# A four-layer graph network on eight cores: value loads put behind the threshold loads, the head of the attention moved into the stage before it, graph 0 in f32, and written-out orders for the first graphs

**Profiler page.** One profiled execution on the slowest core, in us unless ns is written; L12 is line 12 of the kernel. 1 busy time (PEld: TensorE's weight loads), 2 busy tenths in 40 slices (PEclk: granted clock), 3 DMA queues, 4 the chain that ended last, 5 costly groups with the idle time before them and its releaser, 6 DMA issues. The chain is left out here.

```text
span 996.6 us, 15145 instructions; the slowest of 8 cores (987.9 to 996.6 us)
## 1 busy us (share of the span) xinstructions
PE 885.3 (89%) x5779; PEld 548.2 (55%) x5779; DVE 811.1 (81%) x1232; ACT 678.4 (68%) x807; POOL 255.1 (26%) x135
## 2 busy tenths in 40 slices
PE   2899994584499999999999999999949999999987
PEld 2799993463144444444444444444525656767876
DVE  4777755798879999999999999999768855869742
ACT  3899991693876888888889888888454252544530
POOL 1111110000324334243433333334211022414220
PEclk9999997555699999999999999999969999999989
DMA  8488833745266766787877777866230001212001
GB/s 225 138 255 260 286 128 105 220 167 153 85 185 207 213 225 212 246 282 221 268 257 234 240 240 232 262 207 220 82 107 11 22 1 64 85 38 90 2 22 65
DMA packets 59354, 163.48 MB, mean 164 GB/s; under 512 B 5272, under 2 KB 28432, under 8 KB 55184
## 3 DMA queue, kind: packets, MB, share of 16 engines
q1 hardware_dynamic: 56688, 158.31, 48.8%
q0 software_dynamic: 2592, 4.20, 2.6%
HBM read 147.61 MB, written 19.07 MB: 167 GB/s over the span
## 5 line engine op out<-in xcount | busy, mean ns | idle before, releaser
L893 PE MATMUL c_p_u<-c_masked,wh 128*128 128x512 f32 x896 | 395.9, 596 | 10.7 <-DVE c_masked L1045 10.5
L893 PEld LDWEIGHTS c_p_u<-c_masked,wh 128*128 128x128 f32 x896 | 168.2, 191 | 211.7 <-issue 197.0
L961 ACT ACTIVATE c_prob<-c_y,exp_bias,bend_sign 128x1024 f32<-128x1024 f32 x128 | 155.6, 1236 | 60.5 <-DVE c_y L1032 45.8
L1045 DVE TENSOR_TENSOR c_masked<-c_prob,adjr 128x1024 f32<-128x1024 f32 x128 | 177.5, 1418 | 4.1 <-PE c_p_u L893 2.9
L850 POOL TENSOR_TENSOR c_acc<-c_acc,c_prob 128x1024 f32<-128x1024 f32 x48 | 116.7, 2432 | 226.2 <-DVE c_acc L850 177.3
L1032 DVE SCALAR_TENSOR_TENSOR c_y<-c_p_e,line_scale,c_y 128x1024 f32<-128x1024 f32 x128 | 157.8, 1273 | 3.6 <-ACT c_y L943 3.6
L943 ACT ACTIVATE c_y<-eb,relu_bias,relu_scale 128x1024 f32<-128x1024 f32 x128 | 153.1, 1233 | 1.1
L282 PE MATMUL a_pw<-a_wt_hi,a_hth 128*128 128x256 f16 x256 | 70.9, 277 | 4.7 <-DVE a_htl L185 2.5
L229 ACT ACTIVATE a_h<-a_xin,a_shift,a_rstd 128x256 f32<-128x256 f32 x128 | 66.1, 600 | 12.9 <-DVE a_shift L179 12.9
L282 PE MATMUL a_pw<-a_wt_hi,a_htl 128*128 128x256 f16 x256 | 71.0, 277 | 0.0
L282 PE MATMUL a_pw<-a_wt_lo,a_hth 128*128 128x256 f16 x256 | 71.0, 277 | 0.0
(11 more groups left out here) (387 smaller groups left out, 1617.2 us busy)
## 6 DMA issues: line engine op xcount, KB each, us to landing
adjr<-in_adj_t SPq DMA_DIRECT2D x128, 512.0 KB, 5.8
a_xin<-in_x SPq DMA_DIRECT2D x16, 1024.0 KB, 8.9
wh_dram<-a_wh SPq DMA_DIRECT2D x16, 1024.0 KB, 10.6
wh<-wh_dram SPq DMA_DIRECT2D x16, 1024.0 KB, 7.1
b_tb<-tau_dram SPq DMA_DIRECT2D x16, 512.0 KB, 5.1
eb<-e_dram SPq DMA_DIRECT2D x16, 512.0 KB, 7.1
adjr<-in_adj SPq DMA_DIRECT2D x16, 512.0 KB, 3.9
c_rinv_all<-z_dram SPq DMA_DIRECT2D x15, 512.0 KB, 4.9
```

The costliest lines, as they stand in the source:

```text
L893: mm = e.matmul(p_u[:, o, half(h)], w, p, start=(t == 0 and n < 2), stop=(t == T - 1 and n >= len(terms) - 2), skip_group_check=True)
L961: e.activation(prob[:, g % PR, :], y[:, g % YR, :], ACT.Exp, bias=shift[:, t, b:b + 1], scale=sg[:, t:t + 1]).then_inc(exp_done, 1)
L1045: e.tensor_tensor(masked[:, g % MR, :], prob[:, g % PR, :], adjr[:, g % ADJ, :], ALU.mult).then_inc(mask_done, 1)
```

**Starting point.**

| before | |
|---|---|
| time, median of 3 runs | 997.68 us (996.77 to 1003.62) |
| the profiled execution | 998.35 us, span 996.6 us on its slowest core, core 3 |
| spans of the 8 cores | 987.9 to 996.6 us |
| TensorE busy | 885.3 us (89%) |
| VectorE busy | 811.1 us (81%) |
| ScalarE busy | 678.4 us (68%) |
| GpSimd busy | 255.1 us (26%) |

**Task.**

```python
h  = relu(layernorm(x))
Wh = einsum('bnf,of->bno', h, W)
ei, ej = Wh @ a1, Wh @ a2
att = ei[:, :, None] + ej[:, None, :]        # 1024 x 1024 for each graph
att = bn(att, g1, b1)                        # over all graphs, one gain for each column j
att = where(att >= 0, att, 0.2 * att)
att = bn(att, g2, b2)
att = softmax(att, axis=2) * adj
x = x + elu(bn(einsum('bij,bjo->bio', att, Wh), g3, b3))
# layers 1 to 3: three more graph layers (mlp, attention over similarities, convolution)
```

**Modification.**

- **The value loads.** The two loads of 1 MB each of the value rows of graphs 0 and 1 (`load_wh`) were issued behind the threshold load of the fourth graph, with twelve threshold loads still to come. They are now issued behind the last one, `wh` 0 behind the first e and the first adjacency tile, `wh` 1 last. The store of e goes one threshold load earlier.
- **The head of the attention.** The placing of e in PSUM, the first three Relus and the first `logits` are issued in the tables stage, before its barrier; they wait for `bends_ready` and `rises_ready`, which VectorE raises at the two tables they read. The buffers `c_y` and `c_p_e` and three semaphores are shared by the two stages for that.
- **Graph 0 in f32.** Tile 1 of graph 0 is no longer split: `high` and `low` leave it out, its product is an f32 one, and the nodes stage stores graph 0's rows of that tile in f32 (one ScalarE copy where there were a copy and a VectorE subtraction for each group).
- **Written orders.** TensorE's order for graphs 0 and 1, and ScalarE's and VectorE's up to graph 2, are written out call by call; behind them the loops go on as before. `first_centre` moves out of the loop. A call for a piece that is done already, such as a Relu of tiles 0 to 2, returns without an instruction.
- **Buffers.** `ecol`, `fcol` and `C` now live to the end of the kernel, and a 128x128 buffer of layers 1 to 3 lies over `C`.

```diff
@@ -191,6 +191,9 @@
             def wh_low(b, g):
                 e.wait_ge(high_done, b * len(LOW) + LOW.index(g) + 1)
+                if b == 0:
+                    e.sem_inc(low_done, 1)
+                    return
                 parts, whole = tiles_of(whs, b, g, True)
                 e.tensor_tensor(parts[:, :, 1, :], whole, parts[:, :, 0, :], ALU.subtract).then_inc(low_done, 1)
@@ -244,8 +247,8 @@
                     plain, whole = tiles_of(wh, b, g, False)
                     e.activation(plain, whole, ACT.Copy).then_inc(plain_done, 1)
                 if g in LOW:
-                    parts, whole = tiles_of(whs, b, g, True)
-                    e.activation(parts[:, :, 0, :], whole, ACT.Copy).then_inc(high_done, 1)
+                    parts, whole = tiles_of(whs if b else wh, b, g, True)
+                    e.activation(parts[:, :, 0, :] if b else parts, whole, ACT.Copy).then_inc(high_done, 1)
             for i in range(-2, B):
                 if 0 <= i + 1 < B:
@@ -400,18 +406,19 @@
                     e.wait_ge(above_done, (b - TAUS + 1) * len(COMPARED))
                     e.wait_ge(signs_done, (b - TAUS + 1) * len(SIGNED))
                 e.dma_start(tb[k][:], tau_dram.rearrange("(b t) n -> b (t n)", t=T)[b].partition_broadcast(P)).then_inc(tau_loaded[k], 16)
-                if b == AHEAD_AT:
+                if b == TAUS - 1:
                     e.wait_ge(e_rows_ready, 1)
                     e.dma_start(e_dram, rows[:]).then_inc(e_stored, 16)
-                    for stored in wh_stored:
-                        e.wait_ge(stored, 16 * (B // 2))
-                    for q in range(2):
-                        load_wh(q)
             e.wait_ge(e_stored, 16)
-            for b in range(2):
-                load_e(b)
-            for g in range(ADJ):
+            for stored in wh_stored:
+                e.wait_ge(stored, 16 * (B // 2))
+            load_e(0)
+            load_adj(0)
+            load_wh(0)
+            for g in range(1, ADJ):
                 load_adj(g)
+            load_e(1)
+            load_wh(1)
         @block.gpsimd
         def _(e):
@@ -471,6 +478,11 @@
                     after(e, signs_used, n - RING + 1)
                     e.activation(signs[:, n % RING, :], tb[b % TAUS][:], ACT.Sign, bias=ecol[:, t, b:b + 1],
                                  scale=-1.0).then_inc(signs_done, 1)
+            e.wait_ge(ahead["e_loaded"][0], 16)
+            e.activation(p_e[:], ahead["eb"][0][:], ACT.Copy).then_inc(e_placed, 1)
+            e.wait_ge(bends_ready, 2)
+            for t in range(FIRST_RELUS):
+                e.activation(y[:, t, :], ahead["eb"][0][:], ACT.Relu, bias=rC[:, t, 0:1], scale=rA[:, t:t + 1]).then_inc(relu_done, 1)
         @block.vector
         def _(e):
@@ -698,8 +710,8 @@
             put(e.tensor_tensor(w, w, wide(C2), ALU.add))
             need(signed)
             need(put(e.tensor_scalar(k8, k8, 1 - SLOPE, None, ALU.mult)))
-            put(e.tensor_tensor(rA, k8, A, ALU.mult))
-            put(e.tensor_tensor(rC[:], C[:], wide(k8), ALU.mult))
+            e.tensor_tensor(rA, k8, A, ALU.mult).then_inc(bends_ready, 1)
+            e.tensor_tensor(rC[:], C[:], wide(k8), ALU.mult).then_inc(bends_ready, 1)
             signed = put(e.tensor_tensor(t1, a0, sg, ALU.mult))
             e.wait_ge(tops_turned, 1)
             need(put(e.tensor_reduce(top[:], pends[0:2 * B, P:2 * P], AX, ALU.max)))
@@ -714,13 +726,19 @@
             need(put(e.tensor_tensor(level[:], tops[:, 0, :], level[:], ALU.subtract)))
             levels = put(e.tensor_scalar(level[:], level[:], -LIFT, None, ALU.add))
             need(turns)
-            put(e.tensor_tensor(al[:], wide(t1), u, ALU.subtract))
+            e.tensor_tensor(al[:], wide(t1), u, ALU.subtract).then_inc(rises_ready, 1)
             need(levels)
             put(e.tensor_tensor(shift[:], w, per_graph(level[:]), ALU.subtract))
+            e.wait_ge(rises_ready, 1)
+            e.wait_ge(e_placed, 1)
+            for t in range(FIRST_LOGITS):
+                e.wait_ge(relu_done, t + 1)
+                e.scalar_tensor_tensor(y[:, t, :], p_e[:], al[:, t, 0:1], y[:, t, :], ALU.mult, ALU.add).then_inc(y_done, 1)
 ADJ = 4
+FIRST_RELUS, FIRST_LOGITS = 3, 1
 def attend_loads(e, S, ahead, wh_dram, e_dram, adj_t):
@@ -795,9 +814,9 @@
         block = ctx.enter_context(nc.Block())
         graph_tile = lambda g: (g // T, g % T)
-        is_split = lambda g: g % T in SPLIT
-        splits = lambda g: (g // T) * len(SPLIT) + len([t for t in SPLIT if t < g % T])
-        split_tile = lambda s: (s // len(SPLIT)) * T + SPLIT[s % len(SPLIT)]
+        is_split = lambda g: g >= T and g % T in SPLIT
+        splits = lambda g: (g // T - 1) * len(SPLIT) + len([t for t in SPLIT if t < g % T])
+        split_tile = lambda s: (s // len(SPLIT) + 1) * T + SPLIT[s % len(SPLIT)]
         summed = lambda g: (g // T) * (T - 1) + max(g % T, 1)
         half = lambda h: slice(h * HALF, (h + 1) * HALF)
         here = lambda b: 0 <= b < B
@@ -919,7 +938,26 @@
                 after(e, rows_ready, b)
                 e.transpose(p_zt[0:T, 0:P], rinv[:], ident[:]).then_inc(rinv_turned, 1)
-            for i in range(B + LAG):
+            products(0, 0)
+            products(0, 1)
+            products(0, 2)
+            products(0, 3)
+            products(0, 4)
+            products(0, 5)
+            sums(0)
+            products(0, 6)
+            products(0, 7)
+            turn_inverse(0)
+            products(1, 0)
+            products(1, 1)
+            products(1, 2)
+            products(1, 3)
+            products(1, 4)
+            sums(1)
+            products(1, 5)
+            turn_inverse(1)
+            products(1, 6)
+            for i in range(2, B + LAG):
                 products(i - 1, 7)
                 products(i, 0)
                 products(i, 1)
@@ -934,9 +972,9 @@
         @block.scalar
         def _(e):
             def relu(b, t):
-                if not here(b):
+                g = b * T + t
+                if not FIRST_RELUS <= g < TILES:
                     return
-                g = b * T + t
                 if t == 0:
                     e.wait_ge(e_loaded[b % 2], (b // 2 + 1) * 16)
                 after(e, exp_done, g - YR + 1)
@@ -944,7 +982,7 @@
                              scale=rA[:, t:t + 1]).then_inc(relu_done, 1)
             def place_e(b):
-                if not here(b):
+                if not 1 <= b < B:
                     return
                 e.wait_ge(e_loaded[b % 2], (b // 2 + 1) * 16)
                 after(e, y_done, b * T)
@@ -997,7 +1035,50 @@
                     e.wait_ge(pv_done, (b + 1) * T)
                 e.activation(u_of(b)[:, o, :], p_u[:, o, :], ACT.Copy).then_inc(u_taken, 1)
-            for i in range(B + LAG):
+            exp(0, 0)
+            exp(0, 1)
+            relu(0, 3)
+            relu(0, 4)
+            exp(0, 2)
+            relu(0, 5)
+            exp(0, 3)
+            relu(0, 6)
+            exp(0, 4)
+            exp(0, 5)
+            relu(0, 7)
+            relu(1, 0)
+            exp(0, 6)
+            relu(1, 1)
+            place_e(1)
+            exp(0, 7)
+            relu(1, 2)
+            exp(1, 0)
+            relu(1, 3)
+            exp(1, 1)
+            exp(1, 2)
...
+            relu(2, 2)
+            relu(2, 3)
+            exp(2, 2)
+            relu(2, 4)
+            relu(2, 5)
+            for i in range(4, B + LAG):
                 exp(i - 2, 3)
                 take(i - 3, 0)
                 high(i - 2, 1)
@@ -1024,9 +1105,9 @@
         @block.vector
         def _(e):
             def logits(b, t):
-                if not here(b):
+                g = b * T + t
+                if not FIRST_LOGITS <= g < TILES:
                     return
-                g = b * T + t
                 e.wait_ge(relu_done, g + 1)
                 e.wait_ge(e_placed, b + 1)
                 e.scalar_tensor_tensor(y[:, g % YR, :], p_e[:], al[:, t, b:b + 1], y[:, g % YR, :],
@@ -1102,7 +1183,62 @@
                 e.wait_ge(centre_done, KD)
                 e.tensor_scalar(minus_centre[:], centre, -1.0, None, ALU.mult).then_inc(centre_done, 1)
-            for i in range(B + LAG):
+            logits(0, 1)
+            mask(0, 0)
+            logits(0, 2)
+            logits(0, 3)
+            mask(0, 1)
+            logits(0, 4)
+            logits(0, 5)
+            mask(0, 2)
+            mask(0, 3)
+            add(0, 3)
+            mask(0, 4)
+            logits(0, 6)
+            logits(0, 7)
+            mask(0, 5)
+            add(0, 5)
+            mask(0, 6)
+            logits(1, 0)
+            logits(1, 1)
+            add(0, 7)
+            mask(0, 7)
+            mask(1, 0)
+            logits(1, 2)
+            logits(1, 3)
+            mask(1, 1)
+            logits(1, 4)
+            invert(0)
+            logits(1, 5)
+            low(1, 1)
+            mask(1, 2)
+            mask(1, 3)
+            inverse_rows(0)
```

(83 more changed lines are left out.)

**After the run.** Faster: a run takes 1.0% less time than it did.

| | before | changed |
|---|---|---|
| time, median of 6 runs each | 1000.03 us (996.77 to 1066.53) | 991.32 us (987.14 to 1020.05) |
| ratio to the kernel before | | 0.9899, 95% interval 0.9873 to 0.9926 |
| the profiled execution | 998.35 us, span 996.6 us | 989.60 us, span 986.9 us |
| spans of the 8 cores | 987.9 to 996.6 us | 975.5 to 986.9 us |

The medians hold runs in which one die was disturbed; the ratio leaves those out. A ratio of 0.9899 is 10.1 us off 998.35 us: the kernel became faster by 1.0%, and 14.1 us had been forecast.

The account below looks back on a forecast made before the run. VectorE was taken to set the pace in the tables and attention head, TensorE further on with VectorE close behind. Gains of 5.5 + 9.6 = 15.1 us, less 1 us, took 997.7 to 983.5 us, range 979 to 989.

Parts of the forecast that it names:

- The value loads: Tables stage: VectorE's 5.54 us wait for a threshold load goes once the value-row loads are issued behind those loads; 5.5 us.
- three sources of the gain: Tables stage and attention head: value loads moved, 5.5 us; head work issued earlier and tile 1 in f32, together 9.6 us.
- VectorE follows for 1 us: Attention: VectorE must follow an earlier TensorE; its idle time at the head covers most of that, 1 us taken back.
- The head in the tables stage: Tail of the tables: Relus, placed e and first logits moved there start TensorE's first product about 2.2 us earlier.
- Tile 1 in f32: Graph 0: unsplit tile 1 brings TensorE to tile 2 near 263.4 instead of 273; 9.6 us, the head's gain included.
- The way to the other side: Graphs 1 to 3: written orders leave VectorE or ScalarE late, TensorE stands 15 us or more, kernel ends near 1000 us.

**Why the prediction was partly right.**

The measured time was 991.32 us, outside the stated range, with a ratio of 0.9899 to the kernel before: about 10 us off, where 14.1 had been forecast (983.5 us, range 979 to 989). On the 997.7 us from which the forecast started, the ratio alone would give 987.6 us, near the slow end of the range. The direction and the three sources of the gain were right. What failed is the step that VectorE would follow an earlier TensorE at a price of 1 us: 3.3 us were lost there. Two terms were also too large, by 1.1 and 0.7 us. With the 2.3 us of the failed step these are the 4.1 us by which the lead at the sums of the fourth graph (graph 3) fell short of 14.1.

Some words recur. The sums of a graph are TensorE's 16 small products that add up its probabilities, from what VectorE and GpSimd have added. The tables' end is the end of VectorE's last table in the stage before the attention. Tile 2 is the third of graph 0's eight tiles. Places are means of the 8 cores of one execution each.

**The main cause of the gain** is two waits at the front of the attention that the change takes off the path: VectorE's wait for a threshold load behind two 1 MB value loads, and TensorE's idle stretch of 4.6 to 6.1 us for graph 0's split tile, with the low clock behind it. The tables end 4.4 us earlier (247.3 to 242.9). From there TensorE's first product comes 2.3 us sooner, and tile 2 another 6.6 us: at tile 2 the kernel is 13.3 us ahead. The stretch from the tables' end to graph 3's sums is 5.7 us shorter (121.6 to 115.9). These sums start 10.0 us earlier (368.9 to 358.9); 0.4 of it go in the middle of the stage, and TensorE's last product of it ends 9.6 us earlier (725.2 to 715.6). The layers behind did not change (266.6 and 266.5 us).

**The value loads: the source right, the size read from one core.** 5.5 us had been taken from the slowest core. The wait was 2.65 to 5.54 us over the cores, 4.3 in the mean. In the changed kernel the tables end 4.4 us earlier in the mean; with the loads moved and nothing else, 4.8 us. While VectorE stood on core 3 of the kernel before, the DMA engines were busy. In this window VectorE was busy for 0.00 us, at a DMA share of 0.96 and 355 GB/s (length; busy us of PE, PEld, DVE, ACT, POOL; clock, DMA share, GB/s):

```profile
190.00:195.00 5.00, 0.28 (x9) 0.14 (x6) 0.00 (x0) 0.00 (x0) 0.00 (x0) 0.50 0.96 355
```

The Trainium skill, "DMA: Bandwidth & Descriptors", section "Issuing engines are not separate DMA queues", says that DMAs run on the same 16 engines and interleave with each other, whichever engine started them. As to the shared engines the trace agrees, as the wait went when the value loads did; all these loads were issued by SyncE, so that other issuers make no difference is not shown here.

**The head in the tables stage: right.** It was forecast that TensorE's first product would come 2.2 us earlier because the first Relus and logits are done before the stage's barrier. On every core it now comes 4.2 us after the last table, where it came 6.5 us after it: 2.3 us.

**Tile 1 in f32: right, 0.7 us too high.** With the head it had been put at 9.6 us. TensorE reaches tile 2 in the mean at 256.3 instead of 269.6 us, 13.3 us earlier, of which 4.4 are the tables' and 8.9 this term. The stretch from its first product to tile 2 had been read from the slowest core (16.4 us, where the mean is 15.8), and the new one took 9.2 us where 8.8 had been reckoned. The clock stayed low for 3.3 to 5.6 us from the first product on, and for 3.1 us on the core that the reckoning read. Two small slips of the sum go with it: eight records at the spacing of 10.63/24 us take 3.5 us and not 3.4, and 997.7 less 14.1 is 983.6.

**VectorE follows for 1 us: wrong, and this is the step that failed.** At tile 2 the kernel was 13.3 us ahead; at graph 3's sums it was 10.0 us ahead. The loss was put down to VectorE's busy share, which did not change (332.28 of 340 us in the steady stretch, 332.34 before). What took most of it is the queue of loads. SyncE issues all loads in one fixed order, and in it the store of graph 0's inverse sums and its reload stand before the adjacency load of graph 1's tile 5. The written orders have that store's data ready late, SyncE stood 11.5 us on it (core 4; 2.2 us before), the load was late, and VectorE waited for it, 1.3 to 3.2 us on seven cores of eight. Its adds came late to TensorE, which waited 1.0 to 1.75 us for graph 1's sums, and its granted clock then fell to the low one of its two levels (1.2 GHz of 2.4) on five of these seven cores for 3.4 us. The clock fell again behind graph 2's sums on four cores.

With that store and its reload put three tiles later in SyncE's order, and no compute instruction moved, the wait for the load, the wait for the sums and the fall of the clock behind it were gone on all cores; the stretch from tables' end to graph 3's sums was 112.2 us for 115.9. Of these 3.7 us, 2.5 lie between the sums of graph 0 and those of graph 2, where the late load acts. Another 1.1 lie behind graph 2's sums, where the clock fell on two cores instead of four behind an unchanged wait of 0.94 us; that this too is due to the store is not shown. The ratio to the kernel before was 0.9851 (0.9812 to 0.9890), an interval that overlaps that of the changed kernel (0.9873 to 0.9926), so the gain rests on the traces. In this execution the stretch was 9.4 us shorter than before, where the forecast for it had been 8.6.

**The written orders** had not been given a price of their own. With the loops of before put back and all else of the change kept, the same stretch took 116.2 us and the ratio was 0.9875 (0.9822 to 0.9929): no difference that these runs can tell. In the loops TensorE waits for graph 0's sums (1.05 to 2.38 us) and 1.8 us for a tile of graph 2, in the written orders for the sums of graphs 1 and 2 and for graph 2's split tile. Graph 0 in f32 alone, in the old orders, shows what the orders were meant to mend: of 6.5 us won at tile 2, only 2.8 were left at graph 3, as TensorE stood 2.4 us for graph 0's sums and its clock fell behind them.

**The way to the other side**, waits of 15 us or more in graphs 1 to 3 behind the written orders, was of the right kind and place and far from the right size: 3.3 us (core 4: 1.47, 0.90 and 0.94), 3.4 in the mean, and the kernel before had waited 2.2 us in these graphs.

**Left open.** The waits for graph 2's split tile (0.9 to 1.7 us) and sums (0.94 us) stay with the store put later; no run took them away. What f32 is worth with all else in place, and what the head gives alone, was not run.

**What to carry to other kernels.**

- When an engine is made to start earlier, follow its partners' queues and not only their busy time: one issuing engine with a fixed order of loads and stores makes every load behind a store wait for that store's data. Reordering compute moves when such data is ready, so the load order has to be looked at again with it.
- A short wait of TensorE can cost more than itself, since its clock may fall behind it: read the granted clock in the windows after each wait.
- Read a wait that is to be removed on all cores before it becomes a term of the sum; here it was 2.65 to 5.54 us.

**What the runs showed of the hardware that was not expected.**

- **A wait of about 1.5 us was followed by a fall of the clock.** In the changed kernel TensorE waited 1.47 us up to 297.68 on core 4, did the sums of graph 1 (16 records of 128x1), and then ran at the low clock; the window 300 to 304 us shows 0.59. Of the seven cores that waited 1.0 to 1.75 us there, five fell, core 0 (1.19 us) and core 3 (0.97 us) did not. With graph 0 in f32 and nothing else changed all eight cores waited 2.4 us for graph 0's sums, and all fell. But a wait of 0.94 us before the sums of graph 2 was followed by the low clock on four cores of eight in the changed kernel, and on two of eight with graph 0's inverse store put three tiles later, so the length of the wait alone does not decide, and what else does was not tried. With that store later there was no wait ahead of graph 1's sums (core 1: the sums at 296.77, the next tile 3.68 us), and no fall. The Trainium skill, "TensorE: Matmul & The Clock Gate", section "What's actually happening", has a gate set the clock by how busy the engine was recently; the falls behind waits agree.
- **The same kind of wait comes singly, deep in the steady stretch.** With graph 0's inverse store put later, core 1's VectorE waited 2.78 us at 494.3 with no engine as releaser, as at the late adjacency tile, while its DMA engines were busy all the time (share 1.01, 320 GB/s from 490 to 502 us). TensorE then waited 1.96 us for sums at 501.46, and the window 502 to 510 shows a clock of 0.57. Core 0 of that run shows the same at 521 to 530 us. On core 1 of the changed kernel VectorE waited 2.57 us at 551.09 and TensorE 1.74 us at 558.2, and the window 560 to 564 shows a clock of 0.65. Between 430 and 700 us the clock fell in this way on no core of the kernel before, on one of the changed kernel, on four with the value loads moved alone, on one with graph 0 in f32 alone, on one with the loops of before, and on two with the store later. With the value loads moved alone, TensorE's waits for sums there were 0.3 to 4.1 us, and of the 4.8 us by which the tables ended earlier 2.5 were left at the end of the attention (725.2 to 722.7 us). What sets off these waits was not tried.

Windows and timeline rows of core 1 with the store later:

```profile
490.00:502.00 12.00, 10.04 (x28) 4.43 (x26) 9.22 (x10) 9.02 (x9) 2.90 (x2) 1.00 1.01 320
502.00:510.00 8.00, 8.00 (x21) 4.31 (x21) 6.39 (x5) 4.93 (x6) 2.37 (x2) 0.57 0.89 246
```

```profile
494.30 1.23 DVE L1126 TENSOR_TENSOR c_masked<-c_prob,adjr 128x1024 f32<-128x1024 f32 x1 [2.78 <-issue]
```
